# Cross attention: the exchange's transfers from a second buffer with runs of 3,328 B, and the weights' loads and stores begun by ScalarE

## The edit

`exchange` no longer reads the exponentials' own rows: the exponentials go to two buffers `pr`, the transposition writes to one of two new buffers `tn`, and there the two units of a pair lie side by side. A transfer takes 32 runs of 3,328 B in place of 64 of 1,664 B, in the same 12 transfers and bytes. VectorE's transposition waits until the transfers of two pairs earlier are done; before, ScalarE's exponential waited for those of three pairs earlier. `store` and `load` are begun by ScalarE, behind the exponentials of the odd units, three units behind the pair's first one.

```diff
-TURNED = -(-NKV // 32) * 32
...
         kh = [sb(f"b_kh{j}", [P, KPAD], F32R) for j in range(2)]
         kl = [sb(f"b_kl{j}", [P, KPAD], F32R) for j in range(2)]
         qs = [sb(f"b_qs{j}", [P, 2, NB], F32R) for j in range(2)]
-        pr = sb("b_pr", [P, 6, 4, SEG])
-        pt = [sb(f"b_pt{j}", [P, 2, 4, SEG]) for j in range(2)]
+        pr = [sb(f"b_pr{j}", [P, KPAD]) for j in range(2)]
+        tn = [sb(f"b_tn{j}", [P, 4, 2, SEG]) for j in range(2)]
+        pt = [sb(f"b_pt{j}", [P, 4, 2, SEG]) for j in range(2)]
         ot = sb("b_ot", [P, NB])
         yo = sb("b_yo", [P, 2, QT, LAT])
         rw = [sb(f"b_rw{j}", [P, HID], I32) for j in range(2)]
...
         EVENTS = ring_events()
         AT = {ev: n for n, ev in enumerate(EVENTS)}
 
-        def row(u):
-            return pr[:, u % 6, :, :].rearrange("p c e -> p (c e)")
-
         def half_at(u, half):
             return 1024 if half else u % 2 * 2048
 
...
 
         def sync():
             def exchange(p):
-                s, u = p % 2, 2 * p % 6
+                s = p % 2
                 Q.wait_ge(s_tt, 2 * p + 2)
                 if p >= 2:
                     Q.wait_ge(s_pv, p - 1)
                 for shift in (2, 1, 3):
                     for a in range(4):
                         c = (a + shift) % 4
-                        Q.dma_start(pt[s][32 * c:32 * c + 32, :, a, :], pr[32 * a:32 * a + 32, u:u + 2, c, :]).then_inc(s_move[s], 16)
-
-            def load(i):
-                n, j = BLOCKS[i]
-                if i >= 2:
-                    Q.wait_ge(s_wout[i % 2], 16 * (i // 2))
-                Q.dma_start(rw[i % 2][:, :], raw[n + "w"][j, :, :]).then_inc(s_rin[i % 2], 16)
-                if i:
-                    Q.wait_ge(s_sub, i)
-                Q.dma_start(rz[:, :], raw[n + "z"][j:j + 1, :].broadcast_to([P, HID])).then_inc(s_rin[i % 2], 16)
-
-            def store(i):
-                n, j = BLOCKS[i]
-                Q.wait_ge(s_cast, i + 1)
-                Q.dma_start(wint[n][j, :, :], rw[i % 2][:, :].bitcast(F32)).then_inc(s_wout[i % 2], 16)
+                        Q.dma_start(pt[s][32 * c:32 * c + 32, a, :, :].rearrange("p t e -> p (t e)"),
+                                    tn[s][32 * a:32 * a + 32, c, :, :].rearrange("p t e -> p (t e)")).then_inc(s_move[s], 16)
 
             def store_rows(b, q):
                 if b < L - 1:
...
 
             Q.wait_ge(s_kl0, 2)
             load_keys(1)
-            load(0)
             for b in range(2):
                 for q in range(QT):
                     load_rows(b, q)
             for p in range(PAIRS):
                 exchange(p)
-                i = block_of(p)
-                if i is not None:
-                    store(i)
-                    if i + 1 < len(BLOCKS):
-                        load(i + 1)
                 if p in KEYS_LOAD:
                     Q.wait_ge(s_kl, KEYS_LOAD[p] - 1)
                     Q.wait_ge(s_cnp, 2 * (KEYS_LOAD[p] - 1))
...
                 for t in (range(0, 7), range(7, NKT))[part]:
                     z = t % 2
                     ins = T.matmul(po[z * LAT:(z + 1) * LAT, s * 256:(s + 1) * 256], cn[:, b, t, :],
-                                   pt[s][:, :, :, 32 * t:32 * t + 32], start=(t < 2), stop=(t >= NKT - 2))
+                                   pt[s][:, :, :, 32 * t:32 * t + 32].rearrange("p a z e -> p z a e"), start=(t < 2), stop=(t >= NKT - 2))
                 if part == 1:
                     ins.then_inc(s_pv, 1)
 
...
                 lo, hi, k0, k1 = SIDE[half]
                 at = half_at(u, half)
                 if half == 1:
-                    if u >= 6:
-                        moved(S, u // 2 - 3)
+                    if u >= 2:
+                        S.wait_ge(s_tt, u - 1)
                     if q == 0 and g >= 2:
                         S.wait_ge(s_sm, g - 1)
                     S.wait_ge(s_nm, u + 1)
-                S.activation(row(u)[:, k0:k1], sc[:, at + lo:at + hi], ACT.Exp, bias=nm[:, u % 2:u % 2 + 1],
+                S.activation(pr[u % 2][:, k0:k1], sc[:, at + lo:at + hi], ACT.Exp, bias=nm[:, u % 2:u % 2 + 1],
                              accum_out=den[:, g % 2, q, half:half + 1]).then_inc(s_ex, 1)
 
             def out_latent(g):
...
                 S.wait_ge(s_var, b + 1)
                 S.activation(rstd[:, :], rstd[:, :], ACT.Sqrt).then_inc(s_std, 1)
 
+            def load(i):
+                n, j = BLOCKS[i]
+                if i >= 2:
+                    S.wait_ge(s_wout[i % 2], 16 * (i // 2))
+                S.dma_start(rw[i % 2][:, :], raw[n + "w"][j, :, :]).then_inc(s_rin[i % 2], 16)
+                if i:
+                    S.wait_ge(s_sub, i)
+                S.dma_start(rz[:, :], raw[n + "z"][j:j + 1, :].broadcast_to([P, HID])).then_inc(s_rin[i % 2], 16)
+
+            def store(i):
+                n, j = BLOCKS[i]
+                S.wait_ge(s_cast, i + 1)
+                S.dma_start(wint[n][j, :, :], rw[i % 2][:, :].bitcast(F32)).then_inc(s_wout[i % 2], 16)
+
             project(0)
+            load(0)
             for k in range(NU + OUT_AT):
                 if k % 8 == 5 and k + 3 < NU:
                     project((k + 3) // 4)
...
                     exponent(k, 0)
                 if k >= 64 and k % 64 == LN_VAR + 2:
                     std(k // 64 - 1)
+                if k % 2 and 3 <= k < NU + 3:
+                    i = block_of((k - 3) // 2)
+                    if i is not None:
+                        store(i)
+                        if i + 1 < len(BLOCKS):
+                            load(i + 1)
             std(L - 1)
             for k in range(QT):
                 S.wait_ge(s_nmr, L)
...
 
             def turn(u):
                 V.wait_ge(s_ex, 2 * u + 2)
-                V.transpose(row(u)[:, 0:TURNED], row(u)[:, 0:TURNED]).then_inc(s_tt, 1)
+                if u >= 4 and u % 2 == 0:
+                    moved(V, u // 2 - 2)
+                V.transpose(tn[u // 2 % 2][:, :, u % 2, :], pr[u % 2][:, :].rearrange("p (c e) -> p c e", c=4)).then_inc(s_tt, 1)
 
             def output(g):
                 V.wait_ge(s_sm, g + 1)
...
-            for u in range(6):
-                ins = V.memset(row(u)[:, NKV:KPAD], 0.0)
+            for t in pr:
+                ins = V.memset(t[:, NKV:KPAD], 0.0)
...
                 G.tensor_tensor(kl[b % 2][:, 0:NKV], kv[:, 0:NKV], kh[b % 2][:, 0:NKV].bitcast(F32), ALU.subtract).then_inc(s_kl, 1)
 
             def diagonal(p):
-                s, u = p % 2, 2 * p % 6
+                s = p % 2
                 G.wait_ge(s_tt, 2 * p + 2)
                 if p >= 2:
                     G.wait_ge(s_pv, p - 1)
                 for a in range(4):
                     at = slice(32 * a, 32 * a + 32)
-                    G.tensor_copy(pt[s][at, :, a, :], pr[at, u:u + 2, a, :]).then_inc(s_diag, 1)
+                    G.tensor_copy(pt[s][at, a, :, :], tn[s][at, a, :, :]).then_inc(s_diag, 1)
                     G.wait_ge(s_diag, 4 * p + a + 1)
 
             def sums(g):
```

## The program it belongs to

```python
# attention, for each of 4 batches and 16 heads
C_q, C_kv = Q @ Wq_d, K @ Wkv_d
scores = einsum('bnhl,bkl->bhnk', (C_q @ W_qk).reshape(b, n, H, LKV), C_kv) / sqrt(LKV)
attn = softmax(scores)
out = einsum('bhnk,bkhd->bnhd', attn, (C_kv @ Wv_u).reshape(b, nkv, H, HD))
# feed-forward weights, group of 128
w = (imatrix - repeat(zeros)) * repeat(scales)
```

## Baseline

| | |
|---|---|
| Time, median of two runs | 3131.41 us |
| The profiled execution, its span | 3134.26 us, 3132.5 us |
| Busy over the span: TensorE, VectorE, GpSimd, ScalarE | 84%, 76%, 62%, 44% |
| Attention, about 380 to 1800 us: DMA engines busy, moved | 0.80 to 0.91, 218 to 249 GB/s (200 us stretches from 700 to 1700 us) |
| Feed-forward, 1800 to 3132 us | 0.22 busy, 75 GB/s |
| Waits from 700 to 1700 us: ScalarE for VectorE's maxima | 537.9 us in total |
| the same stretch: GpSimd for the zeros' loads (`b_rz`) | 108.5, 77.7 and 55.3 us (up, down and gate weights) |
| the same stretch: TensorE's weight loads and matmuls for the exchange's transfers | 40.4 and 27.4 us |

### Profiler output for the unedited kernel

The page is one execution under the profiler, slowest core; times in us unless marked ns, Lnnn a source line. Parts: engine busy times, 40 slices in busy tenths (PEclk is TensorE's granted clock), DMA queues, the critical chain, the costliest instruction groups (busy, mean ns, idle before and its releaser), DMA issues. The chain is left out here.

```text
span 3132.5 us, 38524 instructions
## 1 busy us (share of the span) xinstructions
PE 2636.6 (84%) x13600; PEld 1976.9 (63%) x13600; DVE 2375.1 (76%) x2171; ACT 1363.9 (44%) x2095; POOL 1947.1 (62%) x1303
## 2 busy tenths in 40 slices
PE   6786878787777877787778589999999699999997
PEld 3554645455545555465445468888887578888886
DVE  1526667677777867787678569999999689999998
ACT  2242533344344533444344354545544454454543
POOL 1000356554666466645666388888887398888884
PEclk8888978899899989999899799999999899999999
DMA  7305599876898789968897512222221322222221
GB/s 241 132 3 185 190 272 257 242 187 176 244 265 221 203 246 253 256 181 237 244 256 201 184 59 74 68 79 70 74 74 61 128 74 74 74 68 75 73 75 67
DMA packets 225441, 481.25 MB, mean 154 GB/s; under 512 B 36065, under 2 KB 153698, under 8 KB 225250
## 3 DMA queue, kind: packets, MB, share of 16 engines
q1 hardware_dynamic: 220386, 468.77, 51.6%
q10 hardware_dynamic: 4864, 10.03, 0.8%
HBM read 244.24 MB, written 70.85 MB: 101 GB/s over the span
## 5 line engine op out<-in xcount | busy, mean ns | idle before, releaser
L939 ACT ACTIVATE b_pr<-b_sc,b_nm 128x799 f32<-128x799 f32 (+1 forms) x512 | 473.2, 929 | 755.1 <-DVE b_nm L1000 734.8
L1000 DVE TENSOR_REDUCE b_nm<-b_sc 128x1 f32<-128x1604 f32 x256 | 467.4, 1826 | 332.7 <-PE b_sc L875 332.2
L889 PE MATMUL b_po<-b_pt,shared 128*64 128x256 f32 x3328 | 508.7, 429 | 242.2 <-POOL b_pt L1097 110.3
L1378 DVE SCALAR_TENSOR_TENSOR c_acc<-c_ps,c_sd,c_acc 128x1024 f32<-128x1024 f32 x448 | 572.5, 1282 | 92.4 <-PE c_ps L1276 92.4
L1097 POOL COPY b_pt<-b_pr 32x832 f32<-32x832 f32 x512 | 448.7, 876 | 199.2 <-DVE b_pr L1004 171.9
L1320 ACT ACTIVATE c_scaled<-c_ps,c_sgu 128x1024 f32<-128x1024 f32 x336 | 375.3, 1117 | 447.7 <-PE c_ps L1276 437.7
L889 PEld LDWEIGHTS b_po<-b_pt,shared 128*64 128x64 f32 x3328 | 272.0, 150 | 427.0 <-issue 290.9
L1004 DVE STREAM_TRANSPOSE b_pr<-b_pr 128x1632 f32<-128x1632 f32 x256 | 478.7, 1870 | 1.3 <-ACT b_pr L939 0.3
L875 PE MATMUL b_sc<-b_kh,b_qs 128*128 128x402 f32 (+1 forms) x1024 | 412.1, 402 | 67.9 <-ACT b_pr L939 63.2
L1431 POOL TENSOR_TENSOR c_sum_u<-c_sum_u,c_scaled 128x1024 f32<-128x1024 f32 x168 | 404.9, 2410 | 75.8 <-ACT c_scaled L1320 74.8
L1431 POOL TENSOR_TENSOR c_sum_g<-c_sum_g,c_scaled 128x1024 f32<-128x1024 f32 x168 | 404.8, 2410 | 69.2 <-ACT c_scaled L1320 68.5
(11 more groups left out here) (175 smaller groups left out, 3495.9 us busy)
## 6 DMA issues: line engine op xcount, KB each, us to landing
b_pt<-b_pr SPq DMA_DIRECT2D x1536, 104.0 KB, 3.6
c_uw_int<-wint_u SPq DMA_DIRECT2D x56, 512.0 KB, 3.4
c_gw_int<-wint_g SPq DMA_DIRECT2D x56, 512.0 KB, 3.4
c_dw_int<-wint_d SPq DMA_DIRECT2D x56, 512.0 KB, 3.4
a_cx<-in_b_ctxT SPq DMA_DIRECT2D x16, 1608.0 KB, 11.0
b_rw<-in_c_gw SPq DMA_DIRECT2D x28, 512.0 KB, 4.7
b_rz<-in_c_gz SPq DMA_DIRECT2D x28, 512.0 KB, 6.4
wint_g<-b_rw SPq DMA_DIRECT2D x28, 512.0 KB, 3.0
```

The costliest lines, as they stand in the source:

```text
L889: ins = T.matmul(po[z * LAT:(z + 1) * LAT, s * 256:(s + 1) * 256], cn[:, b, t, :], pt[s][:, :, :, 32 * t:32 * t + 32], start=(t < 2), stop ...
L939: S.activation(row(u)[:, k0:k1], sc[:, at + lo:at + hi], ACT.Exp, bias=nm[:, u % 2:u % 2 + 1], accum_out=den[:, g % 2, q, half:half + 1]). ...
L1000: V.tensor_reduce(nm[:, u % 2:u % 2 + 1], both, AXY, ALU.max, negate=True).then_inc(s_nm, 1)
L1378: V.scalar_tensor_tensor(out=total, in0=pair[SLOT[x, j] % 4][:, :], scalar=scale(x, j), in1=total, op0=ALU.mult, op1=ALU.add).then_inc(s_a ...
```

## On the chip

Slower: a run takes 1.7% more time than it did.

The changed kernel takes 3189.22 us (median of 11 runs, 3176.73 to 3198.43) against 3134.80 us of the kernel before on the same chip (10 runs): a ratio of 1.0171, 95% interval 1.0148 to 1.0195. It is slower, where about 3% faster was forecast.

What follows compares the result with a forecast made beforehand. The prediction took a ring through GpSimd and the DMA queue to bound attention pairs with weight blocks; gains of 92 and 13 us gave 3131 - 105 = about 3026, stated as 3035 us, range 2960 to 3120 us.

Steps and rivals of the forecast that it cites:

- The limit: Attention pairs with a weight block: GpSimd's diagonal copies follow the subtract, so a pair can't be quicker than the ring.
- The ring: GpSimd and queue: subtract, cast, store and load begun, zeros landing, next subtract; a turn near 11.4 us, 10.3 after.
- The weights no longer stand in line: Weights' queue: zeros land in about 6 us instead of 7.1; 1.1 us less for 84 pairs, or 92 us.
- The sum: Whole kernel: 3131 - 105 = about 3026 us, from gains of 92 and 13 us; stated as 3035 us.
- Runs twice as long: Exchange: halved runs occupy the DMA engines perhaps a quarter less, and SyncE begins the transfers sooner.
- The 44 pairs without a block: Attention pairs without a weight block: may gain 0.3 us each from an earlier exchange, 13 us.
- The rival named: Attention loop: ScalarE stall and transpose wait add 0.8 us to 84 pairs, about 3200 us; slower by over 2%: 0.12.
- A stall of ScalarE: Loop from maximum to exponential to scores: ScalarE stalls on the cast; part of the rival's 0.8 us per pair.
- The transpose's wait: VectorE's new transpose waits for transfers one unit earlier; part of the rival's 0.8 us per pair.

## Looking back

### Why the prediction was wrong

The main cause of the loss is that the weights' stores and loads, once begun by ScalarE, were no longer in order with the exchange's transfers (the twelve by which a pair's partition groups change places). With this move alone, and no other part of the change, the kernel took 3187.2 us against 3127.5 us, a ratio of 1.019, as much as the whole change's 1.017 within the intervals. With the weights still begun by ScalarE but the old order kept by two counters the ratio was 1.007.

- **The limit was named rightly for the kernel before.** In pairs with a weight block the pace was to be set by a ring: GpSimd's subtract and cast of a block, the store and the next loads, the block's zeros landing, the next subtract, with GpSimd's diagonal copies (its part of the exchange) behind it. The trace agrees: GpSimd's subtract starts about 0.1 us behind the zeros' landing in the mean, and 79 of 80 weighings (TensorE's matmuls with the exchanged pair) begin within 0.4 us of the last copy. The ring was put at 11.4 us; the trace has 11.9.
- **"The weights no longer stand in line" with the exchange, so the zeros land in 6 us in place of 7.1: this is the step that failed.** The line was no cost; it was what kept the two streams apart. On one queue SyncE began an exchange, then the weights, then the next exchange; from a store's issue to the landing of the zeros behind it passed 7.8 us, and 0.52 MB of the exchange moved in that time. Begun by ScalarE, the weights of every second pair start 2.5 to 5.5 us into its exchange (before 7.7 us at least, 9.5 in the mean), 0.66 MB of the exchange moves beside them, and both land later: zeros 7.6 us in place of 6.9, exchange 13.1 in place of 10.5, the store 3.9 in place of 3.0. The ring went to 12.4 us in place of the 10.3 forecast.
- **The sum had no term for an exchange that lands too late.** It priced the ring alone. After the change the ring is no longer what TensorE's weighing waits for: in every second pair the exchange takes 14.8 us and lands 7.9 us behind GpSimd's copies, and all 40 of these weighings begin right behind it. TensorE's idle time before the weighing rose from 242.2 to 274.5 us, and 274.4 us of it now end with the exchange.
- The Trainium skill bears on this in "DMA: Bandwidth & Descriptors". Its section "Queues, rings and completion order" says that each DMA engine goes round robin between the queues that have work, packet by packet. Its section "Issuing engines are not separate DMA queues" says that beginning transfers from several engines "will only save the time on the sequencer it takes to initiate the DMA". The traces agree in that neither the weights nor the exchange landed sooner in the changed kernel's pairs with a block; they do not show the order of packets within one DMA engine. They add that the move can cost: 1.9% here, where the order was given up.
- **Runs twice as long were to occupy the DMA engines a quarter less: they do not.** A packet of twice the bytes took twice the time, 218 ns in place of 110. In pairs without blocks the DMA engines moved 197 GB/s at 0.73 busy before and 199 at 0.76 after, and SyncE began the twelve transfers in 8.0 us before and 7.8 after, in the mean. With the second buffer and the longer runs alone, the weights back on SyncE, the ratio was 0.999 (0.997 to 1.001). This term of the sum was nothing. The 44 pairs without a block, put at 0.3 us less each, went from 9.06 to 8.89 us.
- **The rival named was half seen.** It had ScalarE stall on the cast, and the new transpose wait for transfers "one unit earlier" (by the diff it is one pair: those of two pairs back in place of three). A stall of ScalarE did not come: from maximum to exponential pass 0.15 us before and after. The transpose's wait did come, 147.5 us of idle time on VectorE, but it is not what cost the time. With the queue moved and the deep buffer kept there is no such wait, TensorE waits for the same late transfers (272.3 us), and the time is the same; with the new buffer and the weights back on SyncE the transposes wait 63.0 us, mostly for GpSimd's copies, and nothing is lost.

Two things stay open. One is the last 0.7% with the old order on two queues: there the exponentials start 0.16 us later per unit (26 us over 168 units) and the stores 0.2 us later behind the cast (17 us over 84 blocks); neither was tested alone. The other is the clock: 16.7 of the 59 us are matmuls that took longer at a lower mean granted clock (0.85 against 0.91 in stretches with blocks), and no run tells whether that only follows from the waits.

### What to carry to other kernels

Moving transfers to another engine's queue also undoes an order that the first queue gave for free. Before it, look which transfer a loop waits for and what would then move beside it. Here the time that the weights were under way followed how much of the exchange moved meanwhile: 7.4 us with 0.47 MB, 7.8 with 0.52, 8.6 with 0.66, 8.9 with 0.74. Ask as well whether the other stream, so far early enough, becomes what ends last. If the move is wanted for another reason, keep the order with semaphores on both sides and see what the new waits cost the engine that begins the transfers; a wait on the exchange's side alone, for the pair's cast or for its store, did nothing here (1.017 and 1.019).

### What the runs showed of the hardware that was not expected

- Beginning a transfer of 104 KB between two sets of 32 partitions takes SyncE about 0.65 us (8.0 us for twelve), with 64 runs of 1,664 B as with 32 of 3,328 B (7.8 us), while the store of 512 KB takes 0.33 us. So neither halving the runs shortened it, nor do more bytes alone make it longer.
- Moving the beginning of the same three transfers by one unit of ScalarE's program, without any new wait, changed the ratio from 1.019 to 1.041: the moment at which one stream meets the other was worth more here than the whole change. The limit changed with it, from the exchange's landing back to the ring, at 13.0 us.
- The packets of the whole execution fell from 225,441 to 176,290, and in the stretch without weights the busy share per byte stayed the same within 3% (270 and 262 GB/s at full share).
